# One packed table instead of three for the addresses of a message step

**Profiler page.** One profiled execution on the slowest core, in us unless ns is written; L12 is line 12 of the kernel. 1 busy time (PEld: TensorE's weight loads), 2 busy tenths in 40 slices (PEclk: granted clock), 3 DMA queues, 4 the chain that ended last, 5 costly groups with the idle time before them and its releaser, 6 DMA issues. The chain is left out here.

```text
span 2020.7 us, 22677 instructions
## 1 busy us (share of the span) xinstructions
PE 1592.0 (79%) x5652; PEld 985.7 (49%) x5653; DVE 942.4 (47%) x2079; ACT 175.1 (9%) x344; POOL 678.2 (34%) x769
## 2 busy tenths in 40 slices
PE   3577677777777749989997997788887777996996
PEld 3473455555555636656663443333333334663453
DVE  5797666666666545556543232222222224554002
ACT  3202000000000011111110000000000001210111
POOL 3500555656656400000000002677777650010000
PEclk9688788978878869999998998899999988997555
DMA  6241866756656400000003113777776650000001
GB/s 209 66 149 54 266 209 207 218 166 176 171 165 175 126 1 1 0 0 0 0 0 146 62 66 132 233 226 207 208 207 194 193 170 5 0 0 0 0 0 51
DMA packets 82864, 225.28 MB, mean 111 GB/s; under 512 B 20011, under 2 KB 26228, under 8 KB 81309
## 3 DMA queue, kind: packets, MB, share of 16 engines
q0 software_dynamic: 51456, 168.95, 28.8%
q1 hardware_dynamic: 27560, 50.79, 7.1%
q10 hardware_dynamic: 3806, 5.01, 0.8%
HBM read 207.28 MB, written 17.42 MB: 111 GB/s over the span
## 5 line engine op out<-in xcount | busy, mean ns | idle before, releaser
L1083 PE MATMUL PSA<-arena 128*128 x1968 | 690.0, 513 | 243.4 <-issue 102.8
L1083 PEld LDWEIGHTS PSA<-arena 128*128 128x128 f32 x1968 | 425.6, 220 | 504.4 <-issue 446.9
L1006 DVE TENSOR_SCALAR arena<-PSA,arena 128x128 f32<-128x128 f32 x656 | 226.2, 349 | 401.0 <-PE PSA L1083 399.4
L989 POOL DMA_INDIRECT arena<-h_rows,XSTU x313 | 296.3, 947 | 214.4 <-PE PSA L1083 143.9
L989 POOL DMA_INDIRECT arena<-rel_rows,arena x313 | 295.9, 945 | 165.3 <-issue 60.7
L1001 DVE TENSOR_TENSOR arena<-arena,PSA 128x520 f32<-128x520 f32 x313 | 216.8, 693 | 62.0 <-DMA arena<-h_rows,XSTU 55.2
L1148 POOL TENSOR_TENSOR sd<-mv,eps 128x2 f32<-128x2 f32 x40 | 7.8, 196 | 634.6 <-DVEq L1133 634.6
L1400 PE MATMUL PSA<-arena 128*128 128x512 f32 x320 | 149.2, 611 | 11.1 <-ACTq L1360 11.1
L1391 PE MATMUL PSA<-XSTU,arena 128*128 128x256 f32 x640 | 149.9, 390 | 0.0
L1530 PE MATMUL PSA<-arena,XSTU 128*128 128x512 f32 x320 | 141.0, 602 | 8.5 <-ACTq L1501 5.0
L1391 PEld LDWEIGHTS PSA<-XSTU,arena 128*128 128x128 f32 x640 | 125.3, 197 | 30.7 <-issue 14.3
(11 more groups left out here) (324 smaller groups left out, 1213.3 us busy)
## 6 DMA issues: line engine op xcount, KB each, us to landing
rel_rows<-arena SPq DMA_DIRECT2D x10, 1024.0 KB, 3.8
arena<-qt SPq DMA_DIRECT2D x16, 585.0 KB
arena<-in_L_ffn_W SPq DMA_DIRECT2D x16, 512.0 KB, 5.4
arena<-h_rows,XSTU POOLq DMA_INDIRECT x313, 3.6
arena<-rel_rows,arena POOLq DMA_INDIRECT x313, 3.6
arena<-in_L_gnn_rel_W SPq DMA_DIRECT2D x4, 1024.0 KB, 11.0
arena<-in_L_gnn_W SPq DMA_DIRECT2D x8, 512.0 KB, 5.2
h_rows<-arena SPq DMA_DIRECT2D x10, 260.0 KB, 2.0
```

What stands on the lines that cost most here:

```text
L989: pool.indirect_dma_start(g_row(r), None, table, bass.IndirectOffsetOnAxis(ap=IDX[:, b:b + 1], axis=0)).then_inc(g_ld[r], 16)
L1006: dve.tensor_scalar(OH[:, r % RO, :], ROW, DSTS[:, bass.ds(i * SLOTS + r, 1)], None, ALU.is_equal).then_inc(oh_ready, 1)
L1083: ins = pe.matmul(PSA[:, bass.ds(bank * 1024 + q * 512, SPAN)], OH[:, r % RO, :], G[:, bass.ds(slot * (H * (HD + 1)) + q * SPAN, SPAN)], s ...
```

**Timings so far.**

| | before |
|---|---|
| median of 3 runs | 2030.72 us (2028.44 to 2036.1) |
| the profiled execution's own time | 2022.51 us |
| its span in the profile | 2020.7 us |
| TensorE matmuls busy | 1592.0 us, 79% |
| VectorE busy | 942.4 us, 47% |
| GpSimd busy | 678.2 us, 34% |
| ScalarE busy | 175.1 us, 9% |
| mean granted TensorE clock | 0.863 |
| `L1083`, the matmuls of the message steps | 690.0 us busy, 243.4 us idle before them |
| `L989`, the gathers of both stages | 592.2 us busy, 379.7 us idle before them |

**Reference program.**

```python
# layer 1: attention, 8 heads; a message is a row of h times 8 weights
msg = h_src * alpha[:, :, None]
out = jnp.zeros((n, h_, d_), x.dtype).at[dst].add(msg).reshape(n, h_ * d_)
...
# layer 3: relations; a message is a row of h_all, chosen by source and edge type
msg = h_all[src, edge_type]
agg = jax.ops.segment_sum(msg, dst, num_segments=n)
```

**Change tried.** The three values of a step, `slot`, `bank` and the count of opened windows, are packed into one integer, `slot * 64 + bank * 16 + opened`, where the table is made. One row of the table goes through the transpose and the DRAM bounce, where it was three. `addresses` loads eight packed integers at once with the runtime range check skipped for all of them, and takes each one apart by a division and two masks; the bank stays multiplied by 16.

```diff
+B_UNIT = 16
+S_UNIT = 4 * B_UNIT
...
-        m.tables = dram("tables", [3, 3 * P], I32)
+        m.tables = dram("tables", [3 * P], I32)
...
-    TABP = tiny(9).rearrange("p (n j) -> p n j", n=3)
-    TBT = late(P).bitcast(I32)[0:9, :]
+    TABP = tiny(3)
+    TBT = late(P).bitcast(I32)[0:3, :]
...
-            pool.dma_start(TBL[0:3, :], m.tables[:, 0:NS]).then_inc(tbl_dr, 16)
+            pool.dma_start(TBL[0:1, :], m.tables[0:NS].unsqueeze(0)).then_inc(tbl_dr, 16)
...
-            dve.tensor_scalar(TABP[:, 2, :], win9, 1.0, None, ALU.add)
...
-            dve.tensor_copy(TABP[:, 0, :], slot_i)
+            dve.tensor_copy(TABP, slot_i)
             dve.tensor_tensor(ksub, ksub, GES[:, :, 8], ALU.add)
-            dve.drain()
-            dve.scalar_tensor_tensor(TABP[:, 1, :], ksub, -3.0, win9, ALU.mult, ALU.add)
+            dve.tensor_scalar(win9, win9, 1.0 + B_UNIT, 1.0, ALU.mult, ALU.add)
+            dve.drain()
+            dve.scalar_tensor_tensor(win9, ksub, -3.0 * B_UNIT, win9, ALU.mult, ALU.add)
+            dve.drain()
+            dve.scalar_tensor_tensor(TABP, TABP, float(S_UNIT), win9, ALU.mult, ALU.add)
...
             def addresses(s):
 
-                PE, clamped = [mybir.EngineType.PE], "computed from the counts and clamped to this range"
-                at = bass.ds(s, BATCH)
-                slots = nc.values_load_multi_w_load_instructions(TBL[0:1, at], engines=PE, min_val=0, max_val=SLOTS - 1, skip_runtime_bounds_check_because=clamped)[1]
-                banks = nc.values_load_multi_w_load_instructions(TBL[1:2, at], engines=PE, min_val=0, max_val=2, skip_runtime_bounds_check_because=clamped)[1]
-                opened = nc.values_load_multi_w_load_instructions(TBL[2:3, at], engines=PE, min_val=1, max_val=NT)[1]
-                return list(zip(slots, banks, opened))
+                packed = nc.values_load_multi_w_load_instructions(
+                    TBL[0:1, bass.ds(s, BATCH)], engines=[mybir.EngineType.PE], min_val=0, max_val=SLOTS * S_UNIT - 1,
+                    skip_runtime_bounds_check_because="computed from the counts and clamped to this range")[1]
+                return [(v // S_UNIT, v & 3 * B_UNIT, v & B_UNIT - 1) for v in packed]
...
-                    ins = pe.matmul(PSA[:, bass.ds(bank * 1024 + q * 512, SPAN)], OH[:, r % RO, :], G[:, bass.ds(slot * (H * (HD + 1)) + q * SPAN, SPAN)],
+                    ins = pe.matmul(PSA[:, bass.ds(bank * (1024 // B_UNIT) + q * 512, SPAN)], OH[:, r % RO, :], G[:, bass.ds(slot * (H * (HD + 1)) + q * SPAN, SPAN)],
```

More of the change, by code:

```diff
@@ L577, in _ @@
             pool.wait_ge(tbt_ready, 1)
-            pool.dma_start(m.tables.rearrange("n (j s) -> (n j) s", j=3), TBT).then_inc(tbl_dr, 16)
+            pool.dma_start(m.tables.rearrange("(j s) -> j s", j=3), TBT).then_inc(tbl_dr, 16)
             pool.wait_ge(tbl_dr, 16)
-            pool.dma_start(TBL[0:3, :], m.tables[:, 0:NS]).then_inc(tbl_dr, 16)
+            pool.dma_start(TBL[0:1, :], m.tables[0:NS].unsqueeze(0)).then_inc(tbl_dr, 16)
             pool.wait_ge(tbl_dr, 32)
@@ L790, in _ @@
             dve.wait_ge(small_ps, 1)
-            dve.tensor_copy(TBT, PS[2][0:9, 0:P])
+            dve.tensor_copy(TBT, PS[2][0:3, 0:P])
             dve.drain().then_inc(tbt_ready, 1)
@@ L916, in _ @@
             pe.wait_ge(tabp_ready, 1)
-            pe.transpose(PS[2][0:9, 0:P], TABP.rearrange("p n j -> p (n j)"), m.ident[:, :]).then_inc(small_ps, 1)
+            pe.transpose(PS[2][0:3, 0:P], TABP, m.ident[:, :]).then_inc(small_ps, 1)
             row_product(6)
```

**After the run.** New time over old: 0.930, so faster.

The changed kernel takes 1889.24 us (median of 4 runs, 1885.14 to 1895.92) against 2031.15 us: a ratio of 0.930, 95% interval 0.927 to 0.934. It is faster by 142 us; the forecast was 91 us.

A forecast was written before the change was run, and what follows sets the result against it. The prediction took TensorE's gaps between batches to bound the first stage, with GpSimd's gathers the next limit and nearly the second stage's floor already. 2030.7 - 74 - 18 = 1939 us; likeliest 1940 us, range 1905 to 1980.

The forecast's parts named there:

- the lump between batches: First message stage, TensorE: stops between batches of eight steps make nearly all its 141 us idle time, so TensorE sets the pace.
- a sum of 3.6 us for the lump: TensorE's sequencer between batches: three loads 0.6 to 0.8 us apart plus eight range checks, 1.3 us together, no matmul issued.
- the next limit is GpSimd: First stage after the change: a gather takes 0.95 us and follows after 0.30, so 313 gathers need 391 us.
- Whether the register operations come up front or under the matmuls: TensorE's sequencer: three small register operations added per step, their placement undecided; the new gap was put at 1.3 us.
- TensorE's path through the first stage: First stage after the change: 351 us plus 39 batches with a 1.3 us gap each, 402 us.
- two limits so close: First stage: TensorE at 402 us and GpSimd at 391, with ring start and drain, give 418 us, 74 less.
- the second stage would give back 18 us: Second message stage: 438 us against GpSimd's floor of 391; of the 47 us between, 18 come back.
- The sum of 1939 us: Whole kernel: 2030.7 us less 74 in the first stage and 18 in the second.
- the masks, worked out anew at each use: Rival, TensorE: five uses a step add 5.8 us a batch against 2.8 saved, 2148 us; chance of slower 0.02.

**Why the change won, and why by half more than forecast.**

The cause, shown: before, TensorE's sequencer spent 4.5 us between two batches of eight message steps on loading registers and checking their range, 3.6 us of that visible as idle TensorE. This lump of work made TensorE set the pace of the first message stage. The change brings it down to one load of 0.59 us and a few register operations a step. TensorE is then faster than the next limit, the issue of the gathers on GpSimd at 1.25 us each, and the stages end at that limit. The range check is the larger piece: taken out alone, with all three loads kept, it brought the kernel to 1899.5 us, 131 of the 141 us; packing with the check kept brought it to 1938.4 us, 92 us. That the gathers are the limit now, two runs show: with half of them left out the changed kernel took 1758.1 us, and with all of them at half the bytes 1885.0 us, where it takes 1889.2.

Point by point:

- That TensorE set the pace in the first stage and the lump between batches was nearly all of its idle time: right. The stage went from 499 to 401 us with VectorE and GpSimd as busy as before. That a sum of 3.6 us for the lump fitted the idle time was luck. The checks were priced by adding their durations, 1.3 us, where their starts lie 0.29 us apart and they hold the sequencer for 2.2; and the first 0.9 us of the lump, which lie under the last matmuls of a batch, were counted as visible. The two errors cancel.
- That the next limit is GpSimd at 0.95 + 0.30 us a gather, 391 us for 313: right, and reached. The gathers of the changed kernel start from 201.5 to 595.5 us in the first stage and from 1144.5 to 1535.2 in the second, 1.26 and 1.25 us apart. Whether the register operations come up front or under the matmuls was left open; in the trace they come step by step, and TensorE hardly waits for issue (5.0 us in the stage).
- That TensorE's path through the first stage would still be 402 us, 351 us of matmuls and a gap of 1.3 us in each of 39 batches: wrong, and this is the step that failed. With half of the gathers left out, all the work of TensorE and VectorE in that stage was through in 326 us, 290 of matmuls and 36 of idle time, 12 of these before the first matmul. So both terms were too large. The larger error is that the matmuls were kept at what they took at a mean granted clock of 0.83. Three batches of the kernel before show what the clock does to the same 32 matmuls (start and end, length, busy time and records of TensorE, weight loads, VectorE, ScalarE and GpSimd, the clock as a share of full speed, the DMA share and GB/s):

```profile
400.40:407.70 7.30, 7.25 (x32) 5.99 (x32) 5.25 (x13) 0.00 (x0) 4.67 (x5) 1.00 0.72 229
411.70:420.80 9.10, 8.94 (x32) 7.14 (x32) 6.14 (x15) 0.00 (x0) 5.19 (x6) 0.81 0.57 163
423.80:434.10 10.30, 10.17 (x32) 8.04 (x32) 6.21 (x15) 0.00 (x0) 5.41 (x6) 0.71 0.55 152
```

At 1.00, the level of 2.4 GHz, they take 7.25 us; at 0.81 and 0.71, means between this level and that of 1.2 GHz (0.5), they take 8.94 and 10.17. In the changed kernel the mean of the stage is 0.97, and with half of the gathers 0.98. The smaller error is the gap, added in full though the sequencer runs ahead: a load that starts at 409.4 us in the changed kernel lies beside matmuls that end at 409.88.
- That two limits so close would cost 27 us above the floor, 418 us: wrong by the same step. TensorE is not close, so the stage takes 401 us: 394 from the first gather to the last, and 7 of drain, the work behind the last gather. That 401 is almost the 402 of TensorE's path is chance. The gain is 98 us and not 74.
- That the second stage would give back 18 us: it gave 29, from 439 to 410. The gathers fill it without a gap, and its drain behind the last gather is shorter, 18 us against 23. With the check alone taken out it took 409 us, so the checks had held it up.
- The sum took its differences from a profiled execution of 2022.5 us and its start from a median of 2030.7. Between the profiled executions the spans differ by 131 us, between the medians the times by 142. The sum of 1939 us is 50 too high: about 24 us in the first stage (17 of the pace, and 7 because the stage was taken to end at 693 us and its drain runs to 700), 11 in the second, 4 elsewhere and 11 from there.
- That the masks, worked out anew at each use, would slow TensorE below the pace of before: it did not come. `FUSED_REGOPS` at the matmul line grew from 984 to 1640, five a step, but with a median of 0.079 us, and they run under the matmuls.

Not isolated: the clock. It rose with every kernel that shortened the lump (0.92 in the first stage with the check put back, 0.93 with the check alone taken out, 0.97 with the change). In the kernel before TensorE had stood for 3.1 to 4.4 us between batches; in the changed kernel it mostly pauses for under 1 us, and from 310 to 490 us the clock is 1.00. An estimate from the rows of the kernel before: from 400.43 us on, six batches took 12.5 us each on average, and the first of them, at a clock of 1.00, took 11.3 to the start of the next, against 10.0 us for eight gathers. So of the 2.5 us a batch that the change won in the first stage, about half was the lump itself and about half the lower clock beside it. No run changed the one without the other. The matmul time alone does not measure the clock: four matmuls on their own, as they often come in the changed kernel, are recorded with 1.14 us, where 32 in a row at a clock of 1.00 take 0.91 for each four.

The Trainium skill says in "Perfetto Trace Analysis", section "Per-engine timelines", that for an instruction of the sequencer alone the profile reports only its execution, and not the fetch ahead of it or the update behind. The traces here agree: 0.146 + 0.018 us of records stand for 0.29 us of the sequencer. The same page, section "What 'DMA-bound' means", names the DMA-issuing engine's sequencer as a limit of its own, seen as a track that is solid with records, which are descriptor generation and no movement of data. The run with gathers of half the bytes agrees that the issue can be a limit of its own: a record stays at 0.946 us, and the time at 1885 us. The track is not solid here, though: the records fill 0.946 of each 1.25 us, and the issue sets the pace all the same.

**What to carry to other kernels.**

Work of a sequencer (register loads, comparisons, asserts) is not in any engine's busy time; look for it where an engine on the path stops in regular lumps that end with "issue", or with a producer that had long been ahead, and price it from the starts of the records and not from their durations. A range check at run time on eight loaded values held the sequencer as long as three loads, 2.2 us each, so look at it before packing the values. When waits of TensorE are removed, do not keep its matmul time at the old clock: here it rose from 0.83 to 0.97 in the stage. And when a limit is removed, measure how far the next one lies from it, for example by leaving out half of the other work; here two paths that looked 11 us apart on paper were at least 68 apart (394 us of gathers, 326 of the rest). An experiment that adds work is worth something only when the trace shows the added work: a second table load written into the changed kernel left its time at 1890.9 us, but the trace has the same 82 loads as without it, so that run says nothing of slack on TensorE.

**What the runs showed of the hardware.**

A register load of eight values by TensorE's sequencer takes 0.59 us, and in the kernel with three loads the next starts 0.6 to 0.8 us after its start. A range check takes 0.29 us a value from start to start, with records of 0.146 and 0.018 us. GpSimd issues an indirect DMA of 128 rows every 1.25 us when it waits for nothing, 0.946 us of record and 0.30 to the next, and half the bytes per row (121 GB/s instead of 231) leave both as they are. The same 32 matmuls take 7.25, 8.94 and 10.17 us at a mean granted clock of 1.00, 0.81 and 0.71.
